# An RWKV-6 time mix with an MLP: another order for four engines in the middle and last stages

## The chip, the cores and the metric

The kernel runs on all eight NeuronCores of one Trainium2 chip, each with two of the sixteen sequences and no exchange between them. The metric is device time in microseconds of the slowest core. Three runs of the kernel before gave 184.71, 184.89 and 184.89 us, median 184.89.

In this text TensorE is PE of the profile (PEld its weight loads), VectorE is DVE, ScalarE is ACT, GpSimd is POOL, and SP issues most DMAs. A tile on PSUM is a result of TensorE that another engine copies out ("drains").

## The reference, cut to what matters

```python
xn = layernorm(x)                                  # x: 16 x 512 tokens x 256 channels
# time mix
xx = shift(xn) - xn                                # the token before, minus the token
m  = tanh((xn + xx * maa_x) @ w1)                  # five low-rank parts
xw, xk, xv, xr, xg = (xn + xx * (maa_f + m_f @ w2_f) for f in "wkvrg")
r, k, v, g = xr @ W_r, xk @ W_k, xv @ W_v, silu(xg @ W_g)
w = exp(-exp(time_decay + tanh(xw @ dw1) @ dw2))   # decay of each token and channel
for t in tokens:                                   # 16 heads, state 16 x 16
    y_t = r_t @ (S + u * k_t v_t);  S = S * w_t + k_t v_t
yn  = group_norm(y) * gamma + beta                 # over each head
att = (yn * g) @ W_o
# MLP with dequantised weights
z   = layernorm(xn) * ln_gamma + ln_beta
ffn = xn + 0.5 * (silu(z @ fc1 + b1) @ fc2 + b2)
out = x + att + ffn
```

## The kernel before

A core's 1024 tokens are four **units** of 256 tokens. Tiles hold 128 channels or tokens on the partitions. The five engines each run a list of instructions written out by hand, in order; semaphores join them. There is no planner: what stands first in an engine's list and waits holds up all that is behind it.

The middle part is a loop over stages `s = 1, 2` (`for s in range(1, UNITS - 1)`, on TensorE from line 756, ScalarE from 1057, VectorE from 1448). A stage does three things side by side: the MLP and the state of unit `s`, the mixes and projections of unit `n = s + 1`, and the norm and output of unit `q = s - 1`. Ahead of the loop stand the start and unit 0; behind it the last unit, 3, with its output.

The steps that this text speaks of:

- `keys_by_token`, `values_by_token`: TensorE turns K and V so that tokens lie on the partitions; ScalarE copies them (L922) and spreads the values over the positions (L930). `rises` (L608) makes from them what each block of eight tokens adds to the state. ScalarE's `odd_rises` and VectorE's `even_rises` (L1309) bring it to SBUF; VectorE's scan (L1318) runs the state over the blocks.
- `times_r` (L1328): four products of the state with R, some 2.2 us each, in three buffers. `sum_y(s, g)` on TensorE (L636) sums each over the state's rows; `y_out` (L1337) adds the four to what stays inside a block of eight tokens.
- `scores` on TensorE makes the tiles `sc0`, `sc1`, `sc2` for that inside part; `inside_first` on VectorE reads them (L1262 and L1263, L1266, L1269), `inside_last` ends it. `levels` (L1220 to L1249) scales R and K by decays over 2, 4 and 8 tokens; its first instruction needs R.
- `mixes` (L512): four tiles of TensorE for V, W, K and R; ScalarE adds the bias (L874), VectorE multiplies by `xx` (`scale_mix`, L1205), and an accumulating DMA of GpSimd (L442) adds `xn`. The fifth, G, comes later, out of the same products as the decay (`decay_out`, L538 and L542), which wait for a Tanh (L879).
- `mlp_in(s, f)` (part of L472): the first MLP product in four pairs `fc0` to `fc6`. It needs the split of z (`split_z`, L1152), which waits for ScalarE's z (L860). ScalarE's list has the gates, then the squares of `y_out(s)`, then z.
- Group norm of unit `q`: squares on ScalarE, `group_var` on TensorE (L649), `inverse` on VectorE, `deviation` on ScalarE (a square root, with a table load), `group_rstd` on TensorE (two transposes, L658), `group_norm` and `gate` on VectorE (L1369, L1377). `output` (L665, L673) is the second MLP product and the output projection into the tiles `out0` and `out1`. `add_out` (L1188) adds them to the residual that ScalarE prepared (L1003) and `residual` on VectorE completed (L1174, for unit 0 also L1181). SP stores it.

What sets the order around the change besides the lists: seven PSUM banks go round as a ring. `tiles()` (line 62) is the order in which TensorE fills tiles, and each tile takes the bank of the tile seven places before it. `bank_free` makes TensorE wait until that one is drained. `mixes` waits for the banks of all its four tiles, `rises` likewise, before the first product:

```python
def bank_free(pe, at):
    if at >= RING:
        drained(pe, *DRAINED[at - RING])
```

VectorE's tiles (`BY_VECTOR`: scores, rises, outputs, `var`, `rstd`) and ScalarE's are counted by a semaphore each, so both engines must drain in the order of `tiles()`.

Of the kernel before, what the change touches and what calls it, by code (L numbers as in the profile page):

```python
# [11 lines left out]
ACT = mybir.ActivationFunctionType  # L12
# [49 lines left out]
def tiles():  # L62

    def of(u, *names):
        return [(name, u) for name in names]

    last = UNITS - 1
    order = of(0, "xn", "w1", *MIXES, "v") + of(1, "xn") + of(0, "td", "mg", "dw", "k", "r")
    order += of(1, "w1") + of(0, "g") + of(1, *MIXES) + of(2, "xn") + of(0, *SCORES, "kt", "vt", "z")
    order += of(1, "v", "td") + of(0, *RISES) + of(1, "k", "mg", "dw", "r")  # L70
    order += of(0, FCS[0]) + of(1, "g") + of(0, *FCS[1:3]) + of(2, "w1") + of(0, FCS[3]) + of(1, "z") + of(0, EARLY[0]) + of(1, *SCORES)
    for s in range(1, last):
        n, q = s + 1, s - 1
        order += of(s, "kt", "vt") + of(n, *MIXES) + of(s, FCS[0], *RISES, FCS[1]) + of(q, "var") + of(s, FCS[2])
        if n < last:
            order += of(n + 1, "xn")
        order += of(s, FCS[3])
        if q == 0:
            order += of(q, EARLY[1])
        order += of(n, "v", "td", "k") + of(q, "rstd") + of(n, "mg", "dw", "r") + of(q, *OUTS) + of(n, "g", "z")  # L80
        if n < last:
            order += of(n + 1, "w1")
        order += of(n, *SCORES)
    s, q = last, last - 1
    order += of(s, "kt", "vt", FCS[0]) + of(q, "var") + of(s, *RISES, *FCS[1:]) + of(q, "rstd")
    return order + of(q, *OUTS) + of(s, "var", "rstd")
# [23 lines left out]
def time_mix_and_mlp(nc, x, vectors, time_maa_w1, time_maa_w2, decay_w1, decay_w2, w_proj, w_o,  # L110
                     fc1_q, fc1_s, fc2_q, fc2_s, fc2_b, out):
    ctx = ExitStack()
    with ctx:
# [229 lines left out]
        def _(sp):  # L343
# [30 lines left out]
            def store(u):  # L374
                drained(sp, OUTS[-1], u)
                sp.dma_start(out_v[:, u * TT:(u + 1) * TT], resid[u % 2][:, :, :]).then_inc(out_stored[u % 2], 16)
# [89 lines left out]
        def _(pe):  # L466
# [194 lines left out]

            def mlp_products(out, q, t, alone=False):

                for f in range(FT):
                    last = nc.tensor.matmul(out, y1[q % 2][:, f, t * P:(t + 1) * P], fc2_sb[:, f], start=(f == 0),  # L665
                                            stop=(alone and f == FT - 1))
                return last
# [33 lines left out]

            def final_start(t):

                u = UNITS - 1
                bank_free(pe, len(AT) + t)
                drained(pe, FCS[-1], u)
                mlp_products(final_ps[t][:, 0:C], u, t)

# [44 lines left out]
            early_mlp(0)  # L753
            scores(1)
            sum_y(0, 2)
            for s in range(1, UNITS - 1):
                n, q = s + 1, s - 1
                keys_by_token(s)
                values_by_token(s)
                if s == 1:  # L760
                    sum_y(q, GROUPS - 1)
                mixes(n)
                mlp_in(s, 0)
                rises(s)
# [8 lines left out]
                project(n, V_, "v")  # L773
                decay_rank(n)
                sum_y(s, 0)
                project(n, K_, "k")
                group_rstd(q)
# [32 lines left out]
            group_var(u)  # L810
            final_start(1)
            group_rstd(u)
            for t in range(TT):
# [3 lines left out]
        def _(act):  # L817
# [239 lines left out]
            for s in range(1, UNITS - 1):  # L1057
                n, q = s + 1, s - 1
                keys_by_token(s)
                values_by_token(s)  # L1060
                for f in MIX_ORDER[:-1]:
                    mix(n, f)
                if s == 1:
                    squares(q)
                mlp_silu(s, 0)
                odd_rises(s)
# [3 lines left out]
                if n + 1 < UNITS:  # L1070
                    xn(n + 1)
                mlp_silu(s, 6)
                if q == 0:
                    early_mlp(1)
                values(n)
                deviation(q)
                decay_rank(n)
# [31 lines left out]
        def _(dve):  # L1109
# [59 lines left out]
            def residual(u):  # L1169
                dve.wait_ge(resid_part, u + 1)  # L1170
                if u == 0:
                    dve.wait_ge(tail_ready, 1)
                r = resid[u % 2][:, :, :]
                b2_in = tt(r, r, b2_sb[:, :].unsqueeze(1).to_broadcast([P, TT, C]), ALU.add)  # L1174
# [8 lines left out]
            def add_out(q):  # L1183
                dve.wait_ge(resid_ready, q + 1)
                for t in range(TT):
# [195 lines left out]
            def final_out(t):  # L1381
                u = UNITS - 1
                dve.wait_ge(resid_ready, u + 1)
                dve.wait_ge(final_filled, t + 1)  # L1384
# [63 lines left out]
            for s in range(1, UNITS - 1):  # L1448
# [10 lines left out]
                for g in range(GROUPS):  # L1459
                    times_r(s, g)  # L1460
                scale_mix(n, G_)
                group_norm(q)
                gate(q)
                carry_over(s + 1)
                if n + 1 < UNITS:
# [3 lines left out]
                y_out(s)  # L1469
                residual(q)  # L1470
                add_out(q)
                split_z(n)
            u = UNITS - 1
            q = u - 1
# [12 lines left out]
            y_out(u, slice(CT // 2, CT))  # L1487
            residual(q)
            residual(u)
            gate_last(u)  # L1490
            add_out(q)
            inverse(u)
            for t in range(TT):
                norm_last(u, t)
# [48 lines left out]
```

## Time and profile before

| what | value |
|---|---|
| median of three runs | 184.89 us |
| the profiled execution's own time | 184.85 us |
| its span, first to last instruction (slowest core, core 7) | 183.1 us |
| spans of cores 0 to 7 | 182.9, 181.9, 182.9, 181.9, 182.5, 182.0, 182.9, 183.1 us |
| mean granted clock of cores 0 to 7 | 0.990, 0.999, 1.000, 1.000, 1.000, 0.999, 0.991, 0.991 |
| busy PE, PEld, DVE, ACT, POOL | 164.2, 124.7, 153.4, 114.3, 34.7 us |

The profile is one execution; all times are microseconds from the start of the span, on core 7 unless another is named. A timeline row has start, duration (of a group that was merged: from its first start to its last end), engine, line, operation, output and input, count, and in brackets how long the engine had been idle and for whom it waited. A matmul's end is modelled, and matmuls overlap; start to start is then the better measure. The granted clock is 1.00 at 2.4 GHz and 0.50 at 1.2 GHz.

On core 7 stage 1 runs from about 69 to 106 us, stage 2 to about 145, the last unit to the end.

### The profile page before, as it was taken

What the parts mean: (1) busy time and instruction counts of PE and PEld (TensorE: products, weight loads), DVE (VectorE), ACT (ScalarE), POOL (GpSimd) and SP (SyncE); (2) the same over time, 40 slices, a digit from 0 to 9 for tenths busy, and PEclk for the clock granted to TensorE, in tenths of its full rate; (3) what the DMA queues carried; (4) which work ended last, traced back from release to release, by engine and by line L of the source; (5) the groups of instructions that cost most, each with busy time, mean ns of one, the idle gap of its engine ahead of it and who ended that gap; (6) DMA issues with size and microseconds to landing.
All of it is one profiled execution on the core that took longest, in us unless ns stands there. A gap on an engine that the chain in (4) does not pass through costs nothing. (4 is left out here: it accounts for less than half of the span.)

```text
span 183.1 us, 4032 instructions; the slowest of 8 cores (181.9 to 183.1 us)
## 1 busy us (share of the span) xinstructions
PE 164.2 (90%) x1602; PEld 124.7 (68%) x1602; DVE 153.4 (84%) x263; ACT 114.3 (62%) x231; POOL 34.7 (19%) x67
## 2 busy tenths in 40 slices
PE   7669898789898967999999688999999999999974
PEld 6447685567786825898666457966778789675962
DVE  2397999999999999999969989999993299994723
ACT  3318589999974807982987479869810879900100
POOL 2639695050000000370020003700200000000000
PEclk9997999999999999999999999999999999999999
DMA  4799991052000000095004010950300100000101
GB/s 100 224 278 284 308 326 48 3 82 38 4 0 0 0 4 0 4 147 86 0 0 63 0 59 4 148 84 0 57 1 9 52 4 4 0 0 0 47 16 57
DMA packets 9523, 11.62 MB, mean 63 GB/s; under 512 B 960, under 2 KB 8992, under 8 KB 9248
## 3 DMA queue, kind: packets, MB, share of 16 engines
q1 hardware_dynamic: 6240, 8.21, 15.3%
q0 software_dynamic: 3264, 3.15, 12.0%
q8 instruction: 13, 0.21, 0.4%
q14 instruction: 6, 0.05, 0.1%
HBM read 7.16 MB, written 1.05 MB: 45 GB/s over the span
## 5 line engine op out<-in xcount | busy, mean ns | idle before, releaser
L1328 DVE TENSOR_TENSOR z_buf<-start,rk 128x2048 f32<-128x2048 f32 x16 | 35.9, 2286 | 0.1
L442 POOL DMA_DIRECT2D mixed<-xnT x12 | 14.9, 1766 | 85.3 <-DVE mixed L1205 85.3
L665 PE MATMUL ring<-fc_sb,y 128*128 128x256 f32 x128 | 29.5, 383 | 0.6 <-ACT y L989 0.6
L665 PEld LDWEIGHTS ring<-fc_sb,y 128*128 128x128 f32 x128 | 23.7, 190 | 5.3 <-issue 1.2
L472 PE MATMUL ring<-hT_hi,fc_hi 128*128 128x256 f32 x64 | 19.4, 304 | 0.0
L636 PE MATMUL y_ps<-z_buf,gather 128*32 128x256 f32 x256 | 17.1, 385 | 2.1 <-DVE z_buf L1328 2.1
L472 PE MATMUL ring<-hT_lo,fc_hi 128*128 128x256 f32 x64 | 18.0, 282 | 0.0
L472 PE MATMUL ring<-hT_hi,fc_lo 128*128 128x256 f32 x64 | 18.0, 281 | 0.0
L874 ACT ACTIVATE mixed<-ring,vec 128x256 f32<-128x256 f32 x40 | 15.7, 496 | 3.7 <-PE ring L512 2.5
L989 ACT ACTIVATE y<-ring,vec 128x256 f32<-128x256 f32 x32 | 13.7, 502 | 5.1 <-PE ring L472 5.0
L1205 DVE TENSOR_TENSOR mixed<-mixed,xx 128x512 f32<-128x512 f32 x20 | 13.1, 685 | 3.0 <-ACT mixed L874 3.0
L636 PEld LDWEIGHTS y_ps<-z_buf,gather 128*32 128x32 f32 x256 | 6.7, 109 | 10.4 <-DVE z_buf L1328 4.2
L472 PEld LDWEIGHTS ring<-hT_hi,fc_hi 128*128 128x128 f32 x64 | 12.1, 188 | 2.2 <-issue 1.7
L472 PEld LDWEIGHTS ring<-hT_lo,fc_hi 128*128 128x128 f32 x64 | 12.1, 189 | 0.1
L472 PEld LDWEIGHTS ring<-hT_hi,fc_lo 128*128 128x128 f32 x64 | 12.0, 188 | 0.0
L567 PE MATMUL ring<-e,head_ones 128*64 128x256 f32 (+2 forms) x64 | 9.1, 415 | 2.9 <-DVE resid L1188 1.7
L712 PE MATMUL y_ps<-early_sb 128*128 128x256 f32 x26 | 9.8, 545 | 1.2 <-DVE early_sb L1389 1.2
L930 ACT ACTIVATE vx<-ring,here 128x512 f32<-128x512 f32 x16 | 9.8, 709 | 0.9 <-PE ring L591 0.9
L1318 DVE TENSOR_TENSOR_SCAN start<-grow,start 128x1056 f32<-128x1056 f32 x4 | 9.3, 2326 | 0.2
L673 PE MATMUL ring<-wo_sb,y_sb 128*128 128x256 f32 x32 | 8.5, 392 | 1.0 <-DVE y_sb L1362 1.0
L712 PEld LDWEIGHTS y_ps<-early_sb 128*128 128x128 f32 x26 | 7.1, 286 | 3.3 <-DVE early_sb L1389 1.2
L953 ACT ACTIVATE g_sb<-ring 128x512 f32<-128x512 f32 x4 | 2.4, 598 | 10.9 <-PE ring L472 10.9
(150 smaller groups left out, 360.3 us busy)
## 6 DMA issues: line engine op xcount, KB each, us to landing
mixed<-xnT POOLq DMA_DIRECT2D x12, 256.0 KB, 5.1
y<-fc_q SPq DMA_DIRECT2D x1, 1024.0 KB, 11.5
y<-fc_s SPq DMA_DIRECT2D x1, 1024.0 KB, 15.5
fc_sb<-fc_q SPq DMA_DIRECT2D x1, 1024.0 KB, 14.9
sc<-fc_s SPq DMA_DIRECT2D x1, 1024.0 KB, 14.6
out<-resid SPq DMA_DIRECT2D x3, 256.0 KB, 2.4
x_sb<-x SPq DMA_DIRECT2D x2, 256.0 KB, 4.3
x_sb<-x SPq DMA_DIRECT2D x1, 512.0 KB, 10.1
```

Source lines behind the costliest of these rows:

```text
L442: nc.gpsimd.dma_start(mixed[f][:, :, :], xnT[:, :, tok(n, 1)], accum_op=ALU.add).then_inc(mix_added[f], 16)
L472: last = nc.tensor.matmul(ring[0:rows, AT[name, u] % RING, part], w, m, start=start, stop=stop)
L567: last = nc.tensor.matmul(ring[rows, AT[name, n] % RING, at:at + width], head_ones[:], e[:, a], start=True, stop=True)
L636: last = nc.tensor.matmul(y_ps[rows, g // 2], gather[:, k], z[:, i * 2 + lo, a], start=(k == 0), stop=(k == STRIPES - 1))
L665: last = nc.tensor.matmul(out, y1[q % 2][:, f, t * P:(t + 1) * P], fc2_sb[:, f], start=(f == 0), stop=(alone and f == FT - 1))
L712: nc.tensor.matmul(out, idle[:, 0:P], idle[:, :], start=True, stop=True)
L874: last = activation(mixed[f][:, a], pair(TILE_OF[f], n)[:, a], ACT.Identity, bias=vec[:, k:k + 1])
L930: last = activation(vx[:, i].rearrange("p t c -> p (t c)"), bank("vt", u), ACT.Copy, scale=here[:, i:i + 1])
L989: last = activation(y1[u % 2][:, f + k], pair(f"fc{f}", u)[:, k], ACT.Silu, bias=vec[:, FC1B + f + k:FC1B + f + k + 1])
L1205: tt(m, m, xx[n % 2][:, :, :], ALU.mult).then_inc(mix_scaled, 1)
L1318: nc.vector.tensor_tensor_scan(s, grow[:, :, :].rearrange("p l i -> p (l i)"), s, 0.0, ALU.mult, ALU.add).then_inc(scan_done, 1)
L1328: tt(z_of(u, g)[:, :, :, :], start[:, g * lanes:(g + 1) * lanes, 0:BLOCKS].unsqueeze(3).to_broadcast([P, lanes, BLOCKS, STEP]), rk[u % 2][ ...
```

## The change

No instruction of arithmetic is added or taken away, except one ScalarE activation of a single column. What is done in another order:

- TensorE turns K and V of unit 1 before the last two state sums of unit 0, which then follow each other.
- In stages 1 and 2 the MLP pair `fc0` stands ahead of the mixes instead of behind them, on TensorE and on ScalarE, and so in `tiles()`.
- On TensorE K's projection stands ahead of the first state sum.
- On ScalarE the square root of the group norm (`deviation`) stands ahead of the early MLP copy and of V's copy, and a Tanh of one column behind it brings the Tanh table back there.
- On VectorE group norm and gate of unit `q` stand ahead of the G mix; `add_out(q)` and `split_z(n)` stand ahead of `residual(q)`. `add_out` now needs only ScalarE's part of the residual, and the store waits for `residual`. In the tail `residual(2)` stands behind `inverse(3)`.
- In the tail TensorE does the last `group_rstd` after five of the eight products of the last `final_start`, no longer behind them.

```diff
@@ tiles()
-    ... + of(0, EARLY[0]) + of(1, *SCORES)
+    ... + of(0, EARLY[0]) + of(1, *SCORES) + of(1, "kt", "vt")
     for s in range(1, last):
         n, q = s + 1, s - 1
-        order += of(s, "kt", "vt") + of(n, *MIXES) + of(s, FCS[0], *RISES, FCS[1]) + of(q, "var") + of(s, FCS[2])
+        if s > 1:
+            order += of(s, "kt", "vt")
+        order += of(s, FCS[0]) + of(n, *MIXES) + of(s, *RISES, FCS[1]) + of(q, "var") + of(s, FCS[2])
@@ SP
             def store(u):
-                drained(sp, OUTS[-1], u)
+                sp.wait_ge(resid_ready, u + 1 + (u == UNITS - 2))
@@ TensorE
-            def mlp_products(out, q, t, alone=False):
+            def mlp_products(out, q, t, meanwhile=None, alone=False):
                 for f in range(FT):
+                    if meanwhile and f == FT * 5 // 8:
+                        meanwhile()
             scores(1)
+            keys_by_token(1)
+            values_by_token(1)
             sum_y(0, 2)
+            sum_y(0, GROUPS - 1)
             for s in range(1, UNITS - 1):
                 n, q = s + 1, s - 1
-                keys_by_token(s)
-                values_by_token(s)
-                if s == 1:
-                    sum_y(q, GROUPS - 1)
+                if s > 1:
+                    keys_by_token(s)
+                    values_by_token(s)
+                mlp_in(s, 0)
                 mixes(n)
-                mlp_in(s, 0)
                 rises(s)
...
                 decay_rank(n)
+                project(n, K_, "k")
                 sum_y(s, 0)
-                project(n, K_, "k")
...
-            final_start(1)
-            group_rstd(u)
+            final_start(1, meanwhile=lambda: group_rstd(u))
@@ ScalarE, in the loop
+                mlp_silu(s, 0)
                 for f in MIX_ORDER[:-1]:
                     mix(n, f)
                 if s == 1:
                     squares(q)
-                mlp_silu(s, 0)
...
                 mlp_silu(s, 6)
+                deviation(q)
+                activation(warm[:], one[:, 0:1], ACT.Tanh)
                 if q == 0:
                     early_mlp(1)
                 values(n)
-                deviation(q)
@@ VectorE
             def residual(u):
...
+                if u < UNITS - 1:
+                    drained(dve, OUTS[-1], u)
             def add_out(q):
-                dve.wait_ge(resid_ready, q + 1)
+                dve.wait_ge(resid_part, q + 1)
             def final_out(t):
-                dve.wait_ge(resid_ready, u + 1)
+                dve.wait_ge(resid_ready, u)
@@ VectorE, in the loop
-                scale_mix(n, G_)
                 group_norm(q)
                 gate(q)
+                scale_mix(n, G_)
...
                 y_out(s)
-                residual(q)
                 add_out(q)
                 split_z(n)
+                residual(q)
@@ VectorE, last unit
-            residual(q)
             residual(u)
             gate_last(u)
             add_out(q)
             inverse(u)
+            residual(q)
```

## Rows read from the trace of the kernel before

**Rows 1.** The page, busy time of the engines and share of the span:

```profile
PE 164.2 (90%) x1602; PEld 124.7 (68%) x1602; DVE 153.4 (84%) x263; ACT 114.3 (62%) x231; POOL 34.7 (19%) x67
```

**Rows 2.** The chain of waits in order of time (start, us, what):

```profile
155.88 4.50 DVE z_buf L1328 x2
...
173.52 3.55 PE ring L665 x16
177.07 0.23 PE ring L658 x2
...
178.33 2.01 PE ring L673 x8
```

**Rows 3.** The table of waits (who for whom: total, times, longest us):

```profile
DVE hT_lo L1152 <- ACT hT_hi L860: 4.7, 2, 4.3
```

**Rows 4.** TensorE's timeline, stages 1 and 2 and the last unit:

```profile
71.53 1.15 PE L512 MATMUL ring<-m_sb,w_sb 32*128 32x256 f32 x16 [0.97 <-DVE p L1266]
74.38 1.89 PE L608 MATMUL ring<-vx,kt_sb 32*32 32x128 f32 x128
91.06 0.38 PE L658 MATMUL ring<-ident,rstd_wide 128*128 128x128 f32 x2
91.40 0.48 PE L538 MATMUL ring<-tdh,w2g_sb 64*128 64x256 f32 x1
112.16 1.89 PE L608 MATMUL ring<-vx,kt_sb 32*32 32x128 f32 x128 [0.70 <-ACT mixed L874]
...
160.43 1.07 PE L636 MATMUL y_ps<-z_buf,gather 128*32 128x256 f32 x16 [0.37 <-DVE z_buf L1328]
```

**Rows 5.** ScalarE's timeline, stage 1 and the tail:

```profile
72.67 3.03 ACT L874 ACTIVATE mixed<-ring,vec 128x256 f32<-128x256 f32 x8 [0.64 <-PE ring L512]
...
90.96 0.38 ACT L879 ACTIVATE tdh<-ring 128x256 f32<-128x256 f32 x1
...
95.49 0.60 ACT L915 ACTIVATE rk<-ring 128x512 f32<-128x512 f32 x1 [0.70 <-PE ring L472]
...
174.24 0.42 ACT L971 ACTIVATE rstd_wide<-var_inv 128x256 f32<-128x256 f32 x1 [3.67 <-DVE var_inv L1344]
```

**Rows 6.** VectorE's timeline, stage 1 and the start of stage 2:

```profile
71.31 1.21 DVE L1269 TENSOR_TENSOR p<-ring,v_sb 128x1024 f32<-128x1024 f32 x1
...
93.44 0.69 DVE L1205 TENSOR_TENSOR mixed<-mixed,xx 128x512 f32<-128x512 f32 x1 [1.77 <-ACT mixed L874]
...
97.28 0.68 DVE L1220 TENSOR_TENSOR e<-e,rk 128x512 f32<-128x512 f32 x1
...
103.61 0.69 DVE L1174 TENSOR_TENSOR resid<-resid,b_sb 128x512 f32<-128x512 f32 x1
104.33 0.69 DVE L1181 TENSOR_TENSOR resid<-resid,early_sb 128x512 f32<-128x512 f32 x1
...
106.27 0.69 DVE L1152 TENSOR_TENSOR hT_lo<-hT,hT_hi 128x512 fp32r<-128x512 f32 x1 [0.46 <-ACT hT_hi L860]
106.88 0.68 DVE L1262 TENSOR_TENSOR y_sb<-ring,v_sb 128x512 f32<-128x512 f32 x1
...
108.41 1.22 DVE L1269 TENSOR_TENSOR p<-ring,v_sb 128x1024 f32<-128x1024 f32 x1
```

**Rows 7.** TensorE's timeline of core 0, at its start:

```profile
7.99 0.70 PE L488 MATMUL ring<-ident,xn_tok 128*128 128x128 f32 x4 [2.08 <-ACT xn_tok L829]
```

**Rows 8.** Core 0 by slices: us, busy engines, then granted clock, DMA share, GB/s:

```profile
8.00:9.00 1.00, 1.00 (x6) 0.91 (x7) 0.00 (x0) 0.27 (x1) 0.73 (x4) 0.71 1.00 299
```

**Rows 9.** TensorE's timeline of core 4, at its start:

```profile
12.65 1.15 PE L512 MATMUL ring<-m_sb,w_sb 32*128 32x256 f32 x16 [0.54 <-ACT m_sb L868]
...
16.16 1.99 PE L472 MATMUL ring<-mixed,wv_sb 128*128 128x256 f32 x8 [0.44 <-DVE mixed L1210]
```

**Rows 10.** TensorE's timeline of core 7, at its start:

```profile
12.67 1.79 PE L512 MATMUL ring<-m_sb,w_sb 32*128 32x256 f32 x16 [0.54 <-ACT m_sb L868]
...
17.22 1.89 PE L472 MATMUL ring<-mixed,wv_sb 128*128 128x256 f32 x8
```

More of the change, by code:

```diff
@@ L70, in tiles @@
     order += of(1, "v", "td") + of(0, *RISES) + of(1, "k", "mg", "dw", "r")
-    order += of(0, FCS[0]) + of(1, "g") + of(0, *FCS[1:3]) + of(2, "w1") + of(0, FCS[3]) + of(1, "z") + of(0, EARLY[0]) + of(1, *SCORES)
+    order += of(0, FCS[0]) + of(1, "g") + of(0, *FCS[1:3]) + of(2, "w1") + of(0, FCS[3]) + of(1, "z") + of(0, EARLY[0]) + of(1, *SCORES) + of(1, "kt", "vt")
     for s in range(1, last):
         n, q = s + 1, s - 1
-        order += of(s, "kt", "vt") + of(n, *MIXES) + of(s, FCS[0], *RISES, FCS[1]) + of(q, "var") + of(s, FCS[2])
+        if s > 1:
+            order += of(s, "kt", "vt")
+        order += of(s, FCS[0]) + of(n, *MIXES) + of(s, *RISES, FCS[1]) + of(q, "var") + of(s, FCS[2])
         if n < last:
@@ L700, in output, with final_start @@
                 output_mix(q, t)
-            def final_start(t):
+            def final_start(t, meanwhile=None):
                 u = UNITS - 1
@@ L706, in final_start @@
                 drained(pe, FCS[-1], u)
-                mlp_products(final_ps[t][:, 0:C], u, t)
+                mlp_products(final_ps[t][:, 0:C], u, t, meanwhile)
             def keep_clock(out, count):
```

## The prediction

> **What bounds the kernel now.** The page's line of engines comes first: TensorE is busy 90% and VectorE 84% of the span [rows 1], so neither stands alone as the bound, and the question for each stage is which of the two waits. The chain of waits answers for the end: it runs over VectorE's state products of unit 3 up to 160.38, over TensorE to 177.30, through VectorE's last normalisation, and back to TensorE at 178.33 [rows 2]. The table of waits answers for stage 2: VectorE's longest wait there is 4.3 us for the z tile [rows 3], behind a TensorE that has no gap from the rises at 112.16 on [rows 4]. So the end of stage 2 is set by TensorE, the start of stage 3 up to the state sum by VectorE, the rest by TensorE. In stage 1 the VectorE timeline shows a wait of 1.77 us in front of the G mix [rows 6]; up to there VectorE has no gap, so nothing that the change does earlier on TensorE or ScalarE can move it.
>
> **The change, part by part.** I walk one chain: stage 1 TensorE, stage 1 VectorE, stage 2 TensorE, stage 3 VectorE, tail. Times are shifts against the profiled execution.
>
> *Turned keys and the second half of the states.* The transposes of unit 1 fill TensorE's wait in front of the third state sum, and the last state sum then waits only for its own state. Below them is VectorE without a gap, so the value alone is 0; if that cover went, it would be a few tenths.
>
> *First MLP pair ahead of the mixes.* The pair now runs in the wait for a PSUM bank. But the seven banks are handed out in the written order: with `fc0` put in front, the last of the four mix tiles takes the bank of `sc2` and no longer that of `sc1`. Before, the mixes start at 71.53, 0.14 after the reader of `sc1` (L1266) is done; the reader of `sc2` starts at 71.31 and takes 1.21 [rows 4, 6], so they start at 71.31 + 1.21 + 0.14 = 72.66. From the start of the mixes to the rises there were 2.85 us (71.53 to 74.38), in which ScalarE drained two mix tiles; the bank of the last rise now needs only the first. ScalarE's eight steps take 3.03 us [rows 5], about 0.36 from start to start, so 0.72 goes off. Rises at 72.66 + 2.13 = 74.79: **+0.41** for TensorE in stage 1. No queue carries it away: TensorE then has no gap up to the R projection.
>
> *K ahead of the first state sum, last Tanh table early.* The products between are the same, so their order is worth 0. What goes is a wait for the Tanh: the rstd transposes start at 91.06 and take 0.23 (the same two at the end [rows 2]), yet the decay products start at 91.40, right behind the Tanh that ends at 90.96 + 0.38 [rows 4, 5]. With both table loads moved up into ScalarE's idle time this gives 91.40 - (91.06 + 0.23) = 0.11, so R is at +0.41 - 0.11 = +0.30. Bounds 0 and 0.2 a stage.
>
> *Group norm ahead of the G mix.* VectorE's wait of 1.77 us is filled with 1.75 us of norm and gate. It does not all arrive: `levels(2)`, before at 97.28, needs R, whose ScalarE copy ran from 95.49 to 96.09 [rows 5, 6]. With R at +0.30 that is 96.39, plus 0.04 to hand over: 96.43, **-0.85**. The G mix itself moves from 93.44 to about 93.8, and with it POOL's issue and the accumulating DMA; the G projection that waits for it moves by the +0.30 of TensorE, so their distance stays within 0.1 us and costs 0. POOL's other issues and SP's keep their order; the stores leave later, behind `residual`, and nobody waits for their buffer before stage 3's end.
>
> *Outputs ahead of the residual.* The split of z follows from the state output through ScalarE, so it shifts by -0.85, from 106.27 to 105.42. The residual was hidden in the wait for that split; now it stands behind it and in front of `inside_first`, with nothing to cover it. For unit 0 it is two instructions, 0.72 from start to start (103.61, 104.33) and 0.60 for the second: 1.32. The split took 0.61 (106.27 to 106.88) [rows 6]. So `inside_first(2)` starts at 105.42 + 0.61 + 1.32 = 107.35: **+0.47** instead of -0.85.
>
> *Stage 2.* The mixes wait again for the reader of `sc2`: 108.41 + 1.22 + 0.47 = 110.10 [rows 6], +0.14 = 110.24; rises 2.13 later, 112.37 against 112.16: +0.21. Less 0.11 for the Tanh: +0.10 at the split of z for unit 3. Then one residual instruction of 0.60 that used to lie in VectorE's waits: `inside_first(3)` at **+0.70**. VectorE has no gap from there to the state products, so the second state sum, before at 160.43 behind the state product [rows 4], comes at +0.70, and TensorE has no slack behind it.
>
> *Last rstd.* The final MLP products ran 3.55 us from 173.52; the rstd followed them, 0.23; then TensorE stood until 178.33 [rows 2]. With the rstd after five of eight products (173.52 + 3.55 x 5/8 = 175.74; its input was ready at 174.24 + 0.42 = 174.66 [rows 5]) VectorE normalises while the other three run, and the mix products follow at 177.30. Gain 178.33 - 177.30 = **-1.03**. Bounds: 0 if the rstd still came last, 1.1 at most.
>
> Sum without anything else: +0.70 - 1.03 = -0.33. The profiled execution took 184.85 around its span of 183.1; the median is 184.89, so the sum needs no correction: 184.5.
>
> *What the sum leaves open: the clock.* In stage 2 TensorE finishes the first MLP pair at about 107.9 and has nothing until 110.24, then 1.15 us of mixes, then nothing until 112.37. The trace of before has no such stretch after its start. In its start it has: on core 0 a gap of 2.08 us that ended at 7.99 was followed by a granted clock of 0.71 in the next slice [rows 7, 8], which is a fall from 2.4 to 1.2 GHz within it. Cores 6 and 7 have mean clocks of 0.991 from a like fall, behind two shorter gaps around four matmuls: core 7 then takes 1.79 us for mixes that core 4, at full clock, does in 1.15. Core 4 starts them at 12.65 and reaches the V projection at 16.16; core 7 starts at 12.67 and reaches it at 17.22 [rows 9, 10]. So one fall costs 1.06 - 0.02 = **1.04 us** of TensorE work. Bounds: 0.64, if it hits the mixes alone (1.79 against 1.15 [rows 9, 10]); 1.89, if the rises run at half speed [rows 4]. Below nothing there is no end: a fall gives no time back. TensorE has no gap from the rises to the z tile, so all of it reaches stage 3. I take 1.04, the price of a whole fall.
>
> The Trainium skill, "TensorE: Matmul & The Clock Gate", section "HAM oscillation — how this bites in real kernels", describes bursts of matmuls with waits between them that start cold again and again; the three cores of this trace that fell after sparse stretches agree, and five cores that did not fall show that it is not certain.
>
> Of eight cores the slowest counts, and each meets the same stretch. The forecast is therefore -0.33 + 1.04 = +0.71: 185.56, said as **185.5**; its own range is 185.0 to 186.4 (both prices, and 0.2 for the steps).
>
> **The rivals.** (1) *The clock holds.* Then the sum stands: 184.5, range 184.0 to 184.9. For it: the gaps of stages 1 and 2 before left it at full on all cores. Against it: the new stretch is 4.4 us with 1.15 us of work in it. (2) *Only the tail counts.* If the residual behind the split found cover (TensorE late at the state sum by itself), 184.85 - 1.03 = 183.8. For it: before, TensorE waited only 0.37 us at that sum [rows 4]. Against it: TensorE would have to lose those 0.7 us elsewhere. (3) *The last rstd brings nothing*, because the transposes between two products of one accumulation, or the residual now in front of the normalisation, eat it: +0.70 with the clock up, 185.5. It decides once VectorE gets the rstd later than at 177.3. Against it: the input is ready 1 us before its place, and a residual takes 0.69 [rows 6].
>
> **How the numbers follow.** Forecast 0.58, rival 1 0.28, rival 2 0.08, rival 3 0.06. About 0.2% (0.37 us) is what a measurement of this kernel can tell from no change. Faster: rival 2, and a bit over half of rival 1: 0.24. Same: the rest of rival 1 and the low end of the forecast: 0.25. Slower: 0.51. Range 184.1 to 186.4, which leaves out most of rival 2 and the ends.
>
> **What would show it.** After: mixes of stage 2 at about 110.2 behind L1269's tile with an idle of over 2 us in front of them; a granted clock under 1 between 110 and 116 on several cores; no wait in front of the G mix; `levels(2)` at 96.4; the residual right behind the split; 178.33 in the tail replaced by a start with no wait behind the MLP products. The forecast is wrong if the clock stays at 1.00 in stage 2, or if VectorE's split of z comes much earlier than 105.4.

## The result and the profile after

The changed kernel took 188.33, 189.23 and 189.87 us, beside 184.81 us for the kernel before (median of four runs): 1.0235 times as long, 95% interval 1.0182 to 1.0288. (Runs in which the cores of one die stand at a lower clock throughout, such as one of 200.22 us here, are left out of every ratio but not of the medians; with it the median is 189.55.) The sign is the one that was forecast; the size, 185.5 with a range of 184.1 to 186.4, was missed by some 4 us.

The profiled execution took 189.87 us, with a span of 188.1 us on its slowest core, core 5; the other seven have 184.7 to 186.3 us. Its line numbers are up to eight higher than before (the mixes are L514, the rises L610, the state sums L638). First the row of granted clock in the page of the kernel after (40 slices of 4.7 us, 9 is full speed):

```profile
PEclk9889999999999999999999995589999999999999
```

Two slices of stage 2 stand at 5. Next TensorE's timeline of core 5 (start, duration, engine, line, tiles, count, idle time before and releaser), the rows that answer to [rows 4]:

```profile
72.44 1.15 PE L514 MATMUL ring<-m_sb,w_sb 32*128 32x256 f32 x16 [0.76 <-DVE p L1277]
74.55 1.89 PE L610 MATMUL ring<-vx,kt_sb 32*32 32x128 f32 x128 [0.97 <-ACT mixed L879]
...
90.33 1.07 PE L638 MATMUL y_ps<-z_buf,gather 128*32 128x256 f32 x16
...
111.33 1.15 PE L514 MATMUL ring<-m_sb,w_sb 32*128 32x256 f32 x16 [2.39 <-DVE p L1277]
113.45 2.81 PE L610 MATMUL ring<-vx,kt_sb 32*32 32x128 f32 x128 [0.97 <-ACT mixed L879]
...
124.85 1.89 PE L474 MATMUL ring<-mixed,wv_sb 128*128 128x256 f32 x8
...
166.73 1.07 PE L638 MATMUL y_ps<-z_buf,gather 128*32 128x256 f32 x16 [0.36 <-DVE z_buf L1336]
```

The mixes of stage 2 wait 2.39 us for the reader of `sc2`; the rises behind them wait 0.97 and then take 2.81 us where those of stage 1 took 1.89. Slices of that stretch on core 5, then on core 2 (us, busy time and instructions of PE, PEld, DVE, ACT, POOL, granted clock, DMA share, GB/s):

```profile
110.00:113.00 3.00, 1.15 (x16) 0.77 (x16) 3.00 (x7) 0.83 (x3) 0.00 (x0) 1.00 0.08 26
113.00:124.00 11.00, 10.55 (x165) 9.96 (x166) 8.48 (x18) 6.47 (x16) 4.90 (x4) 0.53 0.68 97
124.00:127.00 3.00, 3.00 (x21) 2.44 (x21) 3.00 (x2) 2.19 (x4) 0.00 (x0) 1.00 0.02 5
```

```profile
113.00:117.00 4.00, 3.95 (x135) 3.42 (x136) 3.62 (x9) 3.49 (x10) 2.91 (x4) 0.57 0.35 49
```

Behind this stretch of waiting, below called the hole, TensorE fell to 1.2 GHz (half clock), and stayed there for about 10.2 us on core 5, for 3.4 us on core 2. Slice by slice, all eight cores have this fall: 3.4 us on cores 0 and 2, 6.8 us on cores 1, 3, 4, 6 and 7, 10.2 us on core 5. Core 7 falls once more, for 3.4 us, at the start of the last unit. Before, no core was below full clock between 17 us and the last few us.

VectorE's timeline of core 5, which answers to [rows 6]:

```profile
91.47 2.29 DVE L1336 TENSOR_TENSOR z_buf<-start,rk 128x2048 f32<-128x2048 f32 x1 [2.27 <-PE y_ps L638]
...
97.50 0.68 DVE L1228 TENSOR_TENSOR e<-e,rk 128x512 f32<-128x512 f32 x1
...
106.50 0.69 DVE L1158 TENSOR_TENSOR hT_lo<-hT,hT_hi 128x512 fp32r<-128x512 f32 x1 [1.91 <-ACT hT_hi L865]
107.11 0.69 DVE L1182 TENSOR_TENSOR resid<-resid,b_sb 128x512 f32<-128x512 f32 x1
107.83 0.69 DVE L1189 TENSOR_TENSOR resid<-resid,early_sb 128x512 f32<-128x512 f32 x1
108.44 0.68 DVE L1270 TENSOR_TENSOR y_sb<-ring,v_sb 128x512 f32<-128x512 f32 x1
...
150.81 0.69 DVE L1158 TENSOR_TENSOR hT_lo<-hT,hT_hi 128x512 fp32r<-128x512 f32 x1 [4.27 <-ACT hT_hi L865]
```

Two things stand here. The fourth state product at 91.47 waits 2.27 us for the first state sum, a wait that was not there before; the 1.77 us in front of the G mix [rows 6] are gone in its place. The forecast's sign "no wait in front of the G mix" came true, but the wait had only moved. And VectorE now waits 1.91 us for ScalarE in front of the split of z, and does the residual behind it, in front of `inside_first`.

The chain that ended last, in order of time (start, us, what), answers to [rows 2]:

```profile
162.18 4.50 DVE z_buf L1336 x2
...
179.82 2.25 PE ring L669 x10
182.08 0.22 PE ring L660 x2
182.30 1.30 PE ring L669 x6
183.59 1.75 PE ring L677 x8
```

The rstd lies between ten and six of the products, and the mix products follow with no normalisation of VectorE in the chain.

The table sets out where the 5.0 us went between the two profiled executions (core 7 before, core 5 after), as changes of the distance between events that follow each other. Three rows of before, not shown so far, are needed for it: TensorE's V projection of unit 3, VectorE's split of z for it, and the last output:

```profile
119.28 1.89 PE L472 MATMUL ring<-mixed,wv_sb 128*128 128x256 f32 x8
```

```profile
145.11 0.69 DVE L1152 TENSOR_TENSOR hT_lo<-hT,hT_hi 128x512 fp32r<-128x512 f32 x1 [4.28 <-ACT hT_hi L860]
...
180.43 0.42 DVE L1386 SCALAR_TENSOR_TENSOR resid<-ring,resid 128x256 f32<-128x256 f32 x1 [0.44 <-PE ring L673]
```

In the trace of after the last output starts at 185.44, its mix products at 183.43 on TensorE's timeline.

| from, to | before | after | change | forecast |
|---|---|---|---|---|
| start to rises(1) | 74.38 | 74.55 | +0.17 | +0.41 |
| to `levels(2)` | 22.90 | 22.95 | +0.05 | -1.26 |
| to the split of z | 8.99 | 9.00 | +0.01 | 0 |
| to `inside_first(2)` | 0.61 | 1.94 | +1.33 | +1.32 |
| to rises(2) | 5.28 | 5.01 | -0.27 | -0.26 |
| to V of unit 3 | 7.12 | 11.40 | **+4.28** | +1.04 |
| to the split of z | 25.83 | 25.96 | +0.13 | -0.11 |
| to the second state sum | 15.32 | 15.92 | +0.60 | +0.60 |
| to the last mix products | 17.90 | 16.70 | -1.20 | -1.03 |
| to the last output | 2.10 | 2.01 | -0.09 | 0 |
| sum | 180.43 | 185.44 | +5.01 | +0.71 |

(In the first line core 5 had begun stage 1 0.23 us earlier: from the split of z at 68.85 to the rises are 5.70 us, before 69.08 to 74.38 were 5.30.) Two lines carry the error: 1.31 us that VectorE was to gain in stage 1 and did not, and 3.24 us more for the clock.

### The profile page after: what moved, and what is told of

Its sections match the earlier page's. It is cut to its first block and busy times, and to the rows that moved or that the text cites. A ratio compares the mean times of both kernels' runs of the same rounds, so it can differ in the third digit from the quotient of the medians.

```text
span 188.1 us, 4036 instructions; the slowest of 8 cores (184.7 to 188.1 us)
## 1 busy us (share of the span) xinstructions
PE 167.9 (89%) x1602; PEld 127.8 (68%) x1602; DVE 153.9 (82%) x263; ACT 114.7 (61%) x233; POOL 34.2 (18%) x67
## 5 line engine op out<-in xcount | busy, mean ns | idle before, releaser
L474 PE MATMUL ring<-hT_hi,fc_hi 128*128 128x256 f32 x64 | 20.8, 325 | 0.1
L474 PE MATMUL ring<-hT_lo,fc_hi 128*128 128x256 f32 x64 | 19.2, 300 | 0.0
L474 PE MATMUL ring<-hT_hi,fc_lo 128*128 128x256 f32 x64 | 19.1, 299 | 0.0
L638 PE MATMUL y_ps<-z_buf,gather 128*32 128x256 f32 x256 | 17.1, 385 | 1.8 <-DVE z_buf L1336 1.8
L474 PEld LDWEIGHTS ring<-hT_hi,fc_hi 128*128 128x128 f32 x64 | 13.3, 208 | 2.4 <-issue 1.2
L474 PEld LDWEIGHTS ring<-hT_lo,fc_hi 128*128 128x128 f32 x64 | 13.4, 209 | 0.1
L474 PEld LDWEIGHTS ring<-hT_hi,fc_lo 128*128 128x128 f32 x64 | 13.3, 208 | 0.0
L638 PEld LDWEIGHTS y_ps<-z_buf,gather 128*32 128x32 f32 x256 | 6.7, 109 | 9.7 <-issue 3.8
L610 PE MATMUL ring<-vx,kt_sb 32*32 32x128 f32 x512 | 8.5, 312 | 3.7 <-ACT mixed L879 1.9
L610 PEld LDWEIGHTS ring<-vx,kt_sb 32*32 32x32 f32 x512 | 6.9, 111 | 5.4 <-ACT mixed L879 2.7
L716 PE MATMUL y_ps<-early_sb 128*128 128x256 f32 x26 | 9.0, 508 | 1.2 <-DVE early_sb L1397 1.2
## 6 DMA issues: line engine op xcount, KB each, us to landing
x_sb<-x SPq DMA_DIRECT2D x1, 512.0 KB, 10.2
```

What stands on the lines that cost most here:

```text
L474: last = nc.tensor.matmul(ring[0:rows, AT[name, u] % RING, part], w, m, start=start, stop=stop)
L610: last = nc.tensor.matmul(to, kt_sb[tokens, t, keys], vx[tokens, :, t, keys], start=True, stop=True)
L638: last = nc.tensor.matmul(y_ps[rows, g // 2], gather[:, k], z[:, i * 2 + lo, a], start=(k == 0), stop=(k == STRIPES - 1))
```

## The experiments

Twelve runs, two of them of a kernel that had run already, were made on three chips, four on each; each ratio is against the kernel before on the same chip (188.17, 186.74 and 185.06 us). On the first two chips the granted clock also stands at 0.81 for stretches in every kernel that was profiled there (last section), and the kernel before has a mean clock of at most 0.987 on every core. So times on different chips do not show what an edit does, and a comparison of ratios across chips, where one is made below, is rough.

**First chip: the two suspects one by one, and a kernel of the gains alone.**

K back behind the first state sum, in the changed kernel:

```diff
-                project(n, K_, "k")
                 sum_y(s, 0)
+                project(n, K_, "k")
```

> The changed kernel with K's projection behind the first state sum again, all else as changed. Buffer theory: with K ahead, the first state sum ends 2 us later and VectorE's fourth state product waits for its buffer (2.27 us in stage 1 of the profile after); put back, that wait goes, levels(2) stands 1.3 us earlier against the first split of z, and the time falls by 1.3 us, to about 187.9 (against 189.2 changed). The hole in front of the mixes of stage 2 stays (2.3 us), and so do the clock's falls. Rival (the order of K is worth nothing, all the loss is the hole and the clock): no change, 189.2.

The median is 190.74 us beside 188.17; their quotient, 1.014, has no interval, so the time by itself decides little. In the trace the wait in front of the fourth state product is down to 1.08 us on core 0; the expectation had it gone. `levels(2)` stands 28.52 us behind the start of the split of z on core 0; the kernel with the last rstd alone, on the same chip, has 29.36. That is -0.84, and -0.81 to -0.85 on cores 1 to 3, near the -0.85 forecast. On cores 4 to 7, which are at 0.81 until about 101 us in both kernels, it is only -0.06 to -0.29; the third chip, at full clock, settles the size (c3_best_mlp_ahead). The falls in stage 2 stay: seven of eight cores are at half clock there.

Seven spare matmuls of 128x256 into the idle `y_ps` in the hole of stage 2, five ahead of the mixes and two ahead of the rises, in the changed kernel:

```diff
                 mlp_in(s, 0)
+                if s > 1:
+                    filler(s, 5)
                 mixes(n)
+                if s > 1:
+                    filler(s, 2)
                 rises(s)
```

> The changed kernel with seven spare matmuls in stage 2 (five ahead of the mixes, two ahead of the rises, into y_ps, which is free there; their result is not used), so that TensorE is busy in the hole but still waits for the same bank. Clock theory: the granted clock stays at 1.00 in stage 2 on all cores, and the time falls by all that half speed cost, to about 185.6. Rival (the hole costs by its waiting alone, the lower clock is hidden behind VectorE): the clock stays up and the time stays within 0.5 us of 189.2.

190.41 us, 1.0129 [1.0073, 1.0185]. No core is at half clock in stage 2, and from the rises to V are 7.13 to 7.14 us on all eight, as before the change. (Single cores are at half clock elsewhere, at 74 to 77 and 153 to 159 us.) On core 0 of the kernel with K back the same stretch took 11.36 us. So the stretch is long because of the clock, and the clock falls because TensorE has too little work there; nothing in the products themselves became dearer. The time came down less than was expected, as 185.6 would be a ratio of 1.004. K is still ahead here: the fourth state product of stage 1 waits 3.2 to 4.3 us on the eight cores (in a stretch at 0.81), and 0.7 to 1.2 us in b2_k_back_fill below, where K is back as well.

The kernel before with the last rstd moved, and nothing else:

```diff
-            final_start(1)
-            group_rstd(u)
+            final_start(1, meanwhile=lambda: group_rstd(u))
```

> The kernel before with only the last rstd put between the last MLP products. Prediction's step: 1.03 us less, 183.8. From the profile after, the tail is 1.3 us shorter: 183.5. Rival (the normalisation or the switch of the accumulation eats it): 184.8.

187.32 us, 0.9895 [0.9795, 0.9994]. The interval is wide, but TensorE's timeline of core 0 shows the step by itself, from the second state sum to the last mix products:

```profile
160.91 1.07 PE L636 MATMUL y_ps<-z_buf,gather 128*32 128x256 f32 x16 [0.39 <-DVE z_buf L1329]
...
177.61 1.90 PE L675 MATMUL ring<-wo_sb,y_sb 128*128 128x256 f32 x8
```

The distance is 16.70 us, as in the changed kernel, and 17.90 before: -1.20 for this edit alone.

The kernel before with that, with group norm and gate ahead of the G mix, and with square root and Tanh early; MLP pair, K, keys and residual stay where they were:

```diff
+                group_norm(q)
+                gate(q)
                 scale_mix(n, G_)
-                group_norm(q)
-                gate(q)
...
+                deviation(q)
+                activation(warm[:], one[:, 0:1], ACT.Tanh)
                 if q == 0:
                     early_mlp(1)
                 values(n)
-                deviation(q)
```

> The kernel before with the last rstd between the MLP products, group norm and gate ahead of the G mix, and the square root with its tables early; mixes, K, outputs and residual stay as before. If the steps add: stage 1 gains 0.9 us on VectorE, which reaches stage 2 as about 1.2 on TensorE because mixes and ScalarE start earlier; tail 1.0 to 1.3; 182.5. Rival (TensorE bounds stage 2 and takes none of stage 1's gain): 183.6.

185.35 us, 0.9848 [0.9768, 0.9928], faster than the kernel before; the changed kernel, on its own chip, stood at 1.0235.

**Second chip: which edit makes the hole.** The changed kernel again:

> The changed kernel once more, as the measure for what runs beside it on this chip. 2.35% over the kernel before if the chip is like the first one; on a chip whose clock also falls to 0.81 for stretches, 1.5 to 3% over it.

191.89 us, 1.0272 [1.0256, 1.0287]; seven of eight cores are at half clock in stage 2 (core 3 from 111 to 125 us).

The mixes ahead of the MLP pair again, on TensorE, on ScalarE and in `tiles()`:

```diff
-                mlp_in(s, 0)
                 mixes(n)
+                mlp_in(s, 0)
                 rises(s)
```

> The changed kernel with the mixes ahead of the first MLP pair again, on TensorE, on ScalarE and in the order of the banks; K, norm, outputs and last rstd as changed. Clock theory: the hole of 2.4 us goes, the clock stays up in stage 2, and what is left is the wait for the state buffer (+1.3), the residual behind the split (+0.6) and the tail (-1.3): 0.2% over the kernel before, within 0.5%. Rival (the loss comes from the wait for the buffer and the residual, not from the hole): still 1.5% or more over it.

190.52 us, 1.0195 [1.0168, 1.0223], far above the 1.002 of the theory: a miss. The hole did not go away. TensorE's timeline of core 2 of this kernel:

```profile
109.90 2.09 PE L514 MATMUL ring<-m_sb,w_sb 32*128 32x256 f32 x16 [3.02 <-DVE p L1274]
```

The mixes now wait for the reader of `sc1` (L1274), as in the kernel before, and still 3.0 us, since that reader stands behind the residual; on this core they already run at half speed (2.09 against 1.15 us), and six of eight cores fall here. So the theory that the MLP pair alone makes the hole fell here, and the residual came under suspicion.

K back and the spare matmuls together:

> The changed kernel with K behind the first state sum again and with the seven spare matmuls in the hole of stage 2. Both theories of loss taken out: the prediction's sum without a fall, -0.33, and 0.3 more for the tail: 0.3% under the kernel before. Rival (something else in the change costs time): over it.

187.34 us, 1.0024 [1.0005, 1.0043], against 1.0272 for the changed kernel on the same chip: the order of K and the falls in stage 2 together are 2.5%, nearly all of the loss. It stays a little above the 0.997 that was expected, and cores 0, 2 and 4 are at half clock from about 152 to 156 us; the end of this section says where that comes from.

The kernel of the gains, b1_best, with the residual behind `add_out` and the split of z, as the change has it (cut to the loop; the waits and the tail's residual go with it):

```diff
-                residual(q)
                 add_out(q)
                 split_z(n)
+                residual(q)
```

> The kernel of b1_best (before, with the last rstd between the MLP products, norm and gate ahead of the G mix, early square root), and with outputs, split and residual in the changed order. b1_best was 1.5% under the kernel before. Residual theory: 1.3 us behind the split in stage 1 take back what the norm gained there, 0.6 us stand in front of the last unit; 0.4% under before, 1.8 us more than b1_best. Rival (the outputs earlier free a bank for the scores, which pays for it): as b1_best.

187.38 us, 1.0027 [1.001, 1.0044], where 0.996 was expected for the residual without falls; without this edit the ratio was 0.9848 on the first chip, and 0.9869 on the third (b1_best did not run on this one). TensorE's timeline of core 0, with the MLP pair in its old place:

```profile
109.29 2.09 PE L512 MATMUL ring<-m_sb,w_sb 32*128 32x256 f32 x16 [2.65 <-DVE p L1270]
```

The residual alone opens a hole of 2.65 us in front of the mixes. Cores 0 to 3 have it and all fall; on cores 4 to 7 it is 1.83 to 1.86 us, and one of them falls.

**Third chip, at full clock: each order on top of the gains, and the residual taken back.**

b1_best once more:

> The kernel b1_best once more, beside its two variants: 0.985 of the time before, 0.977 to 0.993. If only the last rstd counted it would be 0.990.

182.56 us, 0.9869 [0.9854, 0.9884]: the best of all kernels here.

K ahead of the first state sum, on top of it:

```diff
+                project(n, K_, "k")
                 sum_y(s, 0)
-                project(n, K_, "k")
```

> The kernel b1_best (last rstd, group norm ahead of the G mix, early square root and Tanh) with one more edit: K ahead of the first state sum. Theory (the fourth state product waits for a buffer that the first state sum reads): VectorE stands about 2.3 us in front of the fourth state product of stage 1, and levels(2) comes 29.4 us after the start of the split of z instead of 28.1, that is +1.3 us; about 0.992 of the time before where b1_best is at 0.985. Rival (same products, their order is free, as the prediction had it): no such wait, levels(2) at 28.1, 0.985.

184.30 us, 0.9958 [0.9942, 0.9975], so 0.9% for the order of K. VectorE's timeline of b1_best's rerun (core 0), then of this kernel (core 4):

```profile
82.06 8.93 DVE L1330 TENSOR_TENSOR z_buf<-start,rk 128x2048 f32<-128x2048 f32 x4
...
95.43 0.69 DVE L1222 TENSOR_TENSOR e<-e,rk 128x512 f32<-128x512 f32 x1 [0.47 <-ACT rk L916]
```

```profile
82.81 6.69 DVE L1330 TENSOR_TENSOR z_buf<-start,rk 128x2048 f32<-128x2048 f32 x3
91.38 2.29 DVE L1330 TENSOR_TENSOR z_buf<-start,rk 128x2048 f32<-128x2048 f32 x1 [1.88 <-PE y_ps L636]
...
97.42 0.68 DVE L1222 TENSOR_TENSOR e<-e,rk 128x512 f32<-128x512 f32 x1
```

Four state products without a gap against three, a wait of 1.88 us and a fourth. The states have three buffers, and the fourth product takes the one that the first state sum reads; with K in front, that sum comes two microseconds later. `levels(2)` is 27.02 us behind the start of the split of z (68.41) without the edit and 28.27 (69.15) with it: +1.25, where 1.3 was expected (both distances are 1.1 shorter than the expectation had them from the first chip); at the last output it is +1.4. The 1.74 us between the medians hold 0.3 more, which this reading does not place.

The MLP pair ahead of the mixes, on top of b1_best (the reverse of the edit of a3_mix_first):

> The kernel b1_best with one more edit: the first MLP pair ahead of the mixes, on TensorE, on ScalarE and in the order of tiles. Theory (the pair makes the mixes wait for sc2's reader instead of sc1's, and the hole is too short for a fall when nothing stands in front of the reader): rises +0.4 us in each of the two stages, hidden in stage 1 behind VectorE, so 0.986 to 0.988 where b1_best is at 0.985, no slice at 0.50 in stage 2. Rival (the pair ahead alone brings the falls): 0.50 in stage 2 on several cores, +1.2 to +4 us, 0.992 to 1.007.

184.15 us, 0.9957 [0.9923, 0.999], a miss: 0.986 to 0.988 was expected, and the time lies in the range of the rival. In the profiled execution it is +0.41 at the rises of stage 1 and +0.43 at the last output (core 0, each from the split of z), once and not twice, with no slice at half clock in stage 2. VectorE's timeline of core 0 has `levels(2)` at

```profile
96.41 0.69 DVE L1222 TENSOR_TENSOR e<-e,rk 128x512 f32<-128x512 f32 x1 [0.47 <-ACT rk L916]
```

That is 27.43 us behind the split of z (68.98), beside 28.20 in the kernel before (all cores of both traces are at full clock there): -0.77 with the MLP pair ahead and K behind, where the prediction had -0.85. The median is 1.6 us above b1_best's, and the times are scattered (183.13 to 185.74): in four of the nine runs compared the slowest core has a mean clock of 0.972 to 0.981, where no core of b1_best's four is under 0.989. So the pair ahead seems to bring falls in some runs. Where in the span they lie in those runs isn't shown, as only one run has a trace.

The changed kernel with the residual ahead of `add_out` and the split of z again (the reverse of the edit of b3_best_resid_behind):

> The changed kernel with one part undone: residual ahead of add_out and the split of z again. Theory (the residual in front of inside_first makes the hole of stage 2, and the falls of the clock come with the hole): the mixes of stage 2 start 3.5 us after the split of z instead of 4.8, TensorE's gap in front of them is about 1.1 us instead of 2.4, no or few cores fall to 0.50 there; 1.005 to 1.010 of the time before. Rival (the MLP pair ahead makes the hole, the residual is only hidden work): the gap stays near 2.4 us and most cores fall; 1.02.

185.18 us, 0.998 [0.9954, 1.0005], better than was expected: set against 1.0235 and 1.0272 with it, on other chips, this one edit is some 2.5% of the changed kernel's time. TensorE's timeline of core 0, then of core 7:

```profile
109.71 1.15 PE L514 MATMUL ring<-m_sb,w_sb 32*128 32x256 f32 x16 [0.24 <-DVE p L1275]
112.10 1.89 PE L610 MATMUL ring<-vx,kt_sb 32*32 32x128 f32 x128 [1.24 <-ACT mixed L879]
```

```profile
109.05 1.15 PE L514 MATMUL ring<-m_sb,w_sb 32*128 32x256 f32 x16 [0.24 <-DVE p L1275]
111.43 2.51 PE L610 MATMUL ring<-vx,kt_sb 32*32 32x128 f32 x128 [1.24 <-ACT mixed L879]
```

The gap in front of the mixes is 0.24 us instead of 2.39, and the mixes start 3.50 us behind the split of z, as expected (the gap was put at 1.1). With the same pair of gaps core 7 fell, for 3.4 us, and the seven others did not. Core 5, the slowest of this execution (186.9 us), had fallen earlier, in stage 1:

```profile
75.01 2.81 PE L610 MATMUL ring<-vx,kt_sb 32*32 32x128 f32 x128 [0.97 <-ACT mixed L879]
```

Behind gaps of 0.75 us ahead of the mixes and 0.97 ahead of these rises it was at half clock for some 10 us, and `levels(2)` came 32.95 us behind the split of z, on the other seven 28.65 to 28.67. One core each of after_again (core 7) and a2_fill (core 5) fell at the same place, behind the same gaps (0.98 instead of 0.97 on the latter), and cores 1 and 5 of a3_mix_first behind a single gap of 1.25 us ahead of the mixes. All five belong to the seven traces with the turned keys; in the seven without them no core fell in stage 1. With the keys' transposes gone from there, the gap ahead of the mixes of stage 1 is about 0.28 us longer: 0.75 us where c3_best_mlp_ahead has 0.47, and 1.25 where the kernel before has 0.97. That these 0.28 us bring the falls is not shown: no run tested the turned keys alone. The gaps of stage 2 and the falls of all these kernels side by side (core 0; of before, core 7; of after, core 5):

| kernel | gap ahead of the mixes | ahead of the rises | cores at half clock in stage 2 |
|---|---|---|---|
| before | 0.55 | 0.70 | 0 of 8 |
| c4_best_again | 0.54 | 0.72 | 0 of 8 |
| c3_best_mlp_ahead | 0.25 | 1.23 | 0 of 8 |
| c2_resid_back | 0.24 | 1.24 | 1 of 8 |
| b3_best_resid_behind | 2.65 | none | 5 of 8 |
| a3_mix_first (core 2) | 3.02 | none | 6 of 8 |
| a1_k_back | 2.37 | 0.97 | 7 of 8 |
| after_again | 2.38 | 0.93 | 7 of 8 |
| after | 2.39 | 0.97 | 8 of 8 |

With the MLP pair between mixes and rises one gap is left, with the pair ahead two; the falls go with the long one, which is the residual's, though not on every core: cores 3 and 4 of a3_mix_first had 3.11 and 2.96 us and held. (On the first two chips the gap ahead of the mixes is mostly shorter on cores 4 to 7 than on the core in the table: 1.56 to 1.89 us in after_again, a1_k_back and b3_best_resid_behind.)

The residual has a second place like this, ahead of the rises of unit 3. TensorE's timeline of core 7, before and then after:

```profile
148.72 1.89 PE L608 MATMUL ring<-vx,kt_sb 32*32 32x128 f32 x128 [0.37 <-ACT vx L930]
```

```profile
152.67 2.55 PE L610 MATMUL ring<-vx,kt_sb 32*32 32x128 f32 x128 [0.97 <-ACT y L994]
```

In all seven traces with the residual behind, the gap there is 0.96 to 1.00 us and one to five cores are at half clock somewhere between 149 and 160 us; in the seven with it ahead, the gap is 0.36 to 0.40 and no core is. The falls of b2_k_back_fill and a2_fill near the start of the last unit are these.

## Why the prediction was right and wrong

Two terms of the sum failed: the order of K, put at 0, and the clock, put at 1.04.

*Turned keys:* nothing in time by themselves, as forecast: from the split of z to the rises of stage 1 are 5.70 us in the trace of after and 5.71 in c3_best_mlp_ahead, which has the pair ahead without them. That they leave TensorE a longer gap, and that all five falls of stage 1 on record lie in kernels with it, was not foreseen. *First MLP pair:* its step held: the mixes wait for the reader of `sc2`, and the rises of stage 1 come 0.40 later from the split of z (0.41 forecast).

*K ahead of the first state sum* is the first step that failed. "The products between are the same, so their order is worth 0" looked at TensorE alone; who waits for the moved sum was not asked. The fourth state product does, through a buffer, and its wait is longer than the wait for the Tanh that the step counted. So *group norm ahead of the G mix*, -0.85, never arrived: c3_best_mlp_ahead shows -0.77 with K behind, c1_best_k_ahead +1.25 for K alone. That is 1.3 us of the miss. In stage 2 the same wait takes 0.48 us, and from V of unit 3 to the split of z are 25.96 us instead of 25.83. The other half of this step, the early Tanh, was too large: the two rstd transposes were given 0.23 us by the chain [rows 2], but on the timeline the decay products of stage 1 start 0.31 behind them in c4_best_again and c3_best_mlp_ahead, and 0.34 before. That is 0.03 us and not 0.11, and it makes the difference between -0.77 and -0.85.

*Outputs ahead of the residual* held to 0.02 us: 1.33 for two instructions in front of `inside_first(2)`, 0.60 for the one of stage 3. That it also lengthens TensorE's gap ahead of the rises of unit 3, from 0.37 to 0.97 us, was not in the sum.

*The clock* was the right mechanism in the right place, and the second step that failed is its size: 4.28 us in the table where the sum had 1.04. One fall was priced at 1.04 us, between bounds of 0.64 and 1.89. From the split of z to V of unit 3, where 14.08 us would do at full clock (6.95 to the rises on core 0, and 7.13), the cores took longer by 1.2 us where the half clock lasted 3.4 us, by 2.2 to 2.6 where it lasted 6.8, and by 4.3 on core 5 with 10.2. The unit price was near; the number of units was taken as one, from starts like that of core 7 [rows 10], and the slowest of eight cores was given the price of a single fall. Rival 1, that the clock holds, is refuted by the trace of after, where no core held it. That the stretch is long because of the falls is shown by a2_fill and b2_k_back_fill, in which it takes 7.12 to 7.15 us on every core.

*Last rstd:* -1.20 against -1.03, and the same -1.20 in a4_rstd_only, so rival 3 falls. Rival 2, that the residual finds cover, falls with the 0.60 that reached the second state sum in full. Of the 0.17 between -1.20 and -1.03, 0.15 is a matter of reading: the chain begins a group at the end of the one before it (173.52), the timeline at its own start (173.37).

## What to carry to other kernels

When a product is moved ahead of another, ask who reads or refills what the delayed one releases: with three buffers for four products, a state sum two microseconds later made VectorE wait two in stage 1 (1.88 us at full clock in c1_best_k_ahead, 2.27 in the changed kernel). Work that fills a wait is free only on that side of the wait: behind it, it delays everything that hangs on the waiting engine, here TensorE's mixes. And where a change leaves TensorE a hole like the 2.4 us here, price the half clock behind it by the slowest of all cores (here 4.3 us), or keep products there; between the order that was fast (0.987) and the changed one (1.0235) lay no arithmetic of the kernel at all.

## What the runs showed of the hardware

A fall to 1.2 GHz is not of one length: in the trace of after, behind nearly the same gaps of 2.24 to 2.39 and 0.92 to 0.97 us, it lasted 3.4, 6.8 or 10.2 us, with TensorE busy in it nearly all the time (10.55 of 11 us in core 5's slice). What decides between these stays open: core 3 of after_again, behind 2.39 us, fell for over 13 us. Its core 5, with a gap of 1.72 us, did not fall in stage 2 at all.

On the first two chips a third level shows, in the kernel before with the last rstd moved as in all others. Slices of core 0 (at the third level and after it), then of core 4 of a4_rstd_only:

```profile
26.00:31.00 5.00, 4.54 (x37) 2.67 (x35) 4.79 (x9) 4.96 (x11) 2.92 (x6) 0.81 0.34 90
33.00:38.00 5.00, 4.54 (x30) 3.25 (x28) 4.97 (x9) 5.00 (x11) 2.34 (x2) 1.00 0.10 15
```

```profile
26.00:40.00 14.00, 12.55 (x143) 8.10 (x143) 13.62 (x23) 13.97 (x27) 5.67 (x8) 0.81 0.37 67
```

Cores 0 to 3 are at 0.81 for 6 to 7 us from about 25, cores 4 to 7 for some 15, and again from about 85; the third chip has none of it, and b1_best runs there in 182.56 us instead of 185.35. The Trainium skill, "TensorE: Matmul & The Clock Gate", Part 1, states a peak-current limit that takes a whole die to 13/16 of the clock and holds it while the load lasts. Level and die agree with these rows; the duration does not, since TensorE is as busy on core 0 from 33 to 38 us, at full clock, as from 26 to 31 (4.54 of 5 us in both).
